# Accumulating transfers issued one product later, and a new order of scans, taps and router, in a fused Mamba and mixture-of-experts layer

### What is the reference?

```python
# B, T, N, DM = 2, 128, 64, 256; DI = 512 channels, DS = 16 states, 4 taps, 8 experts
def _mamba_block(xr, W_in, W_conv, b_conv, W_xproj, W_dt, b_dt, A_log, D_param, W_out):
    xz = xr @ W_in.T
    xp, z = jnp.split(xz, 2, axis=-1)
    xc = lax.conv_general_dilated(...)              # depthwise, 4 taps along T
    u = jax.nn.silu(xc + b_conv[None, :, None]).transpose(0, 2, 1)
    x_dbl = u @ W_xproj.T                           # dt_raw (16), B (16), C (16)
    dt = jax.nn.softplus(dt_raw @ W_dt.T + b_dt)
    def step(h, inps):
        dt_t, B_t, C_t, u_t = inps
        dA = jnp.exp(dt_t[..., None] * A)
        h = h * dA + dt_t[..., None] * B_t[:, None, :] * u_t[..., None]
        y = jnp.einsum('bds,bs->bd', h, C_t)
        return (h, y)
    y = ys.transpose(1, 0, 2) + u * D_param
    return (y * jax.nn.silu(z)) @ W_out.T

x = x + layernorm(_mamba_block(layernorm(x)), gamma, beta)
t = x as (B, T*N, DM)
n = layernorm(t)
w = softmax(mean_over_B(n) @ Wr + br)
y = relu(bn(relu(bn(n @ W1[e])) @ W2[e])) @ Wo[e] + bo[e]     # for each of 8 experts
x = t + sum_e w[:, e] * y[e]
```

### Which lines change?

On GpSimd, `add` is split into its waits (`may_add`) and the issue of the transfer (`add`). The waits for a half come first, then the product of the next half, and then the transfer of the first; the small add on `half_bn` that stood ahead of each transfer is gone, but for one in each group. On VectorE, the two drives of a half stand together ahead of its two scans, with the second tap ahead of the second half and the third tap behind it. The transposes, the router and its softmax move one step earlier, and the first z projection waits for the finished expert weights (`w_done`) and no longer for the logits.

```diff
--- before.py
+++ after.py
@@ -420,7 +420,7 @@
                     if d > 0:
                         pe.wait_ge(zs_ready, DC * k + d)
                     elif mix:
-                        pe.wait_ge(lg_step, LG_STEPS * f + 1)
+                        pe.wait_ge(w_done, f + 1)
                     else:
                         pe.wait_ge(relu_done, DC * (p + 1))
                     in_projection(r_ps[:, :], DI + d * P, x_t[par]).then_inc(z_ps, 1)
@@ -431,7 +431,7 @@
                     expert_part(s, 0)
                     if project and s == 0:
                         turn_x(1)
-                    if mix and s == 11:
+                    if mix and s == 10:
                         turn_t(0)
                     if scan and s >= DS - 2:
                         project_z(2 * (s - (DS - 2)))
@@ -446,9 +446,9 @@
                         project_rows()
                     if project and s in (7, 8):
                         project_dt(2 * (s - 7))
+                    if mix and s == 10:
+                        turn_t(1)
                     if mix and s == 11:
-                        turn_t(1)
-                    if mix and s == 12:
                         route()
                     expert_part(s, 2)
                     if project and s < DC:
@@ -636,7 +636,7 @@
                     if project and s == 10:
                         act.wait_ge(comp_ready, p + 1)
                         act.activation(log[:, :, :], log[:, :, :], ACT.Ln).then_inc(ln_ready, 1)
-                    if mix and s == 13:
+                    if mix and s == 12:
                         act.wait_ge(lg_step, LG_STEPS * f + 3)
                         act.activation(lg[:, :, :], lg[:, :, :], ACT.Exp).then_inc(sm_exp, 1)
                     if project and s == 13:
@@ -723,6 +723,12 @@
                     dve.tensor_tensor_scan(hbuf[s % 2][:, c, :], da[s % 2][:, c, :], dbu_ps[:, c % 2, :], 0.0,
                                            ALU.mult, ALU.add).then_inc(scan_done, 1)
 
+                def advance(s, half):
+                    for c in (2 * half, 2 * half + 1):
+                        drive(s, c)
+                    for c in (2 * half, 2 * half + 1):
+                        step(s, c)
+
                 def low_rows():
                     lo = rows_r[1 - par][HALF:P, :]
                     dve.wait_ge(c_row, p + 1)
@@ -765,34 +771,26 @@
                     weighs = experts and s % 2 == 0
                     due = taps(s - 1) if project and 1 <= s <= DC else ()
                     if scan:
-                        drive(s, 0)
-                        drive(s, 1)
-                        step(s, 0)
-                        step(s, 1)
+                        advance(s, 0)
                     if due:
                         convolve(p, u, *due[0])
                     if weighs:
                         weigh(q, par, s // 2, 1)
                     if project and s == 7:
                         low_rows()
-                    if scan:
-                        drive(s, 2)
                     if due:
                         convolve(p, u, *due[1])
                     if scan:
-                        drive(s, 3)
-                    if due:
-                        convolve(p, u, *due[2])
-                    if scan:
-                        step(s, 2)
-                        step(s, 3)
+                        advance(s, 1)
                     if experts and s % 2 == 1 and s < DS - 1:
                         weigh(q, par, s // 2 + 1, 0)
                     elif mix and s == DS - 1:
                         weigh(f, 1 - par, 0, 0)
+                    if due:
+                        convolve(p, u, *due[2])
                     if mix and s == 12:
                         logits()
-                    if mix and s == 14:
+                    if mix and s == 13:
                         shares()
                     if project and s == 9:
                         compensate()
@@ -844,30 +842,38 @@
                     c = c_s[s % 2][:, :].unsqueeze(1).to_broadcast([P, 2, G])
                     pool.tensor_tensor(h, h, c, ALU.mult).then_inc(hp_done, 1)
 
-                def add(g, into, s, half):
+                def may_add(g, s, half):
                     i = DS * g + s
-                    y, h = into[:, two(half), :], hbuf[s % 2][:, two(half), :]
                     pool.wait_ge(hp_done, 2 * i + 1 + half)
                     if s == 0 and half == 0:
                         pool.wait_ge(skip_ready, g + 1)
                     if s > 0:
                         pool.wait_ge(y_moved[half], 16 * i)
-                    pool.tensor_tensor(half_bn[:, half:half + 1], consts[:, 0, 0:1], consts[:, 0, 0:1], ALU.add)
+
+                def add(into, s, half):
+                    y, h = into[:, two(half), :], hbuf[s % 2][:, two(half), :]
                     pool.dma_start(y, h, accum_op=ALU.add).then_inc(y_moved[half], 16)
 
                 for s in range(DS):
                     half = s % 2
                     if mix and s == 0:
+                        may_add(f, DS - 1, 0)
                         product(f, DS - 1, 1)
-                        add(f, yacc[1 - par], DS - 1, 1)
+                        add(yacc[1 - par], DS - 1, 0)
+                        may_add(f, DS - 1, 1)
+                        pool.tensor_tensor(half_bn[:, 0:1], consts[:, 0, 0:1], consts[:, 0, 0:1], ALU.add)
+                        add(yacc[1 - par], DS - 1, 1)
+                        if scan:
+                            product(k, 0, 0)
                     if mix and s in (0, 1):
                         y, z = yacc[1 - par][:, two(half), :], zs[:, two(half), :]
                         pool.wait_ge(y_moved[half], 16 * DS * (f + 1))
                         pool.wait_ge(zs_ready, DC * f + 2 * half + 2)
                         pool.tensor_tensor(y, y, z, ALU.mult).then_inc(gated, 1)
                     if scan and s > 0:
+                        may_add(k, s - 1, 0)
                         product(k, s - 1, 1)
-                        add(k, yacc[par], s - 1, 1)
+                        add(yacc[par], s - 1, 0)
                     gamma, beta = (row[:, c:c + DM].unsqueeze(1).to_broadcast([P, TILES, DM])
                                    for c in (R_GAMMA, R_BETA))
                     if mix and s == 4:
@@ -894,9 +900,12 @@
                         scale_and_bias(LN_O, f)
                     if ahead and s == 14:
                         scale_and_bias(LN_C, k + 2)
-                    if scan:
+                    if scan and s > 0:
+                        may_add(k, s - 1, 1)
                         product(k, s, 0)
-                        add(k, yacc[par], s, 0)
+                        add(yacc[par], s - 1, 1)
+                    elif scan and not mix:
+                        product(k, 0, 0)
                     if mix and s == 9:
                         scale_and_bias(LN_T, f)
```

### What did one profiled run look like?

The page is one execution under the profiler, slowest core; times in us unless marked ns, Lnnn a source line. Parts: engine busy times, 40 slices in busy tenths (PEclk is TensorE's granted clock), DMA queues, the critical chain, the costliest instruction groups (busy, mean ns, idle before and its releaser), DMA issues.

```text
span 5129.6 us, 55546 instructions
## 1 busy us (share of the span) xinstructions
PE 4197.8 (82%) x13184; PEld 2434.0 (47%) x13184; DVE 4480.0 (87%) x5290; ACT 3556.8 (69%) x6434; POOL 4458.4 (87%) x3768
## 2 busy tenths in 40 slices
PE   3358888888888888888888888888888888888899
PEld 1134544454544454554445544444454444554455
DVE  4989999889988889999989989899999889999961
ACT  4567676777776777776777776777776777776653
POOL 4999898988988998898998989999898998898960
PEclk6579999999999999999999999999999999999999
DMA  4767676767676666676666677666676766676750
GB/s 124 161 140 152 148 151 150 152 135 148 150 153 148 150 139 147 147 153 149 151 138 144 151 151 152 148 141 147 148 152 151 151 138 146 149 155 147 155 120 9
DMA packets 253459, 735.86 MB, mean 143 GB/s; under 512 B 30240, under 2 KB 30512, under 8 KB 252528
## 3 DMA queue, kind: packets, MB, share of 16 engines
q0 software_dynamic: 147456, 536.94, 53.1%
q1 hardware_dynamic: 105584, 194.39, 13.2%
HBM read 176.52 MB, written 17.83 MB: 38 GB/s over the span
## 4 chain that ended last, share of the span: by engine, by line
POOL 60%; issue 17%; DMA 9%; PE 6%; DVE 4%; ACT 3%; POOLq 1%; SPq 0%; DVEq 0%; ACTq 0%
POOL hbuf L845 38%; DMA yacc<-hbuf 9%; POOL yacc L856 6%; POOL half_bn L855 3%; PE f_ps L268 3%; POOL zs L888 3%; POOL dt L892 3%; DVE hbuf L723 2%; POOL yacc L867 2%; POOL ln_scale L830 1%; PE f_ps L302 1%; POOL t_acc L882 1%; POOL o_n L879 1%; DVE dtu L699 1%; PE r_ps L321 1%
## 5 line engine op out<-in xcount | busy, mean ns | idle before, releaser
L845 POOL TENSOR_TENSOR hbuf<-hbuf,c_s 128x1024 f32<-128x1024 f32 x1024 | 2699.6, 2636 | 45.8 <-DVE hbuf L723 27.3
L723 DVE TENSOR_TENSOR_SCAN hbuf<-da,dbu_ps 128x512 f32<-128x512 f32 x2048 | 2381.6, 1204 | 226.7 <-DMA yacc<-hbuf 201.6
L481 ACT ACTIVATE da<-dt,vec 128x508 f32<-128x508 f32 x2048 | 1347.2, 708 | 39.1 <-DVE hbuf L723 22.5
L713 DVE TENSOR_TENSOR dbu_ps<-dtu,b_ps 128x512 f32<-128x512 f32 x2048 | 1319.3, 684 | 39.3 <-issue 31.1
L268 PE MATMUL f_ps<-t_t,w_s 128*128 128x512 f32 x2048 | 1092.7, 668 | 300.4 <-DVE t_acc L681 242.0
L521 ACT ACTIVATE h<-f_ps,bn 128x512 f32<-128x512 f32 x1024 | 783.8, 769 | 660.0 <-PE f_ps L268 657.8
L302 PE MATMUL f_ps<-wo_s,h 128*128 128x256 f32 x4096 | 1060.9, 388 | 0.9 <-ACT h L521 0.9
L856 POOL DMA_DIRECT2D yacc<-hbuf x1024 | 914.8, 893 | 109.8 <-issue 109.3
L268 PE MATMUL f_ps<-h,w_s 128*128 128x512 f32 x2048 | 941.0, 597 | 22.8 <-DVE t_acc L681 21.8
L302 PEld LDWEIGHTS f_ps<-wo_s,h 128*128 128x128 f32 x4096 | 762.4, 197 | 216.9 <-issue 131.6
L268 PEld LDWEIGHTS f_ps<-t_t,w_s 128*128 128x128 f32 x2048 | 410.2, 207 | 808.0 <-issue 398.6
(11 more groups left out here) (88 smaller groups left out, 3821.0 us busy)
## 6 DMA issues: line engine op xcount, KB each, us to landing
yacc<-hbuf POOLq DMA_DIRECT2D x1024, 512.0 KB, 5.7
c_s<-c_hbm SPq DMA_DIRECT2D x512, 256.0 KB, 3.5
x_in<-in_x SPq DMA_DIRECT2D x32, 512.0 KB, 5.5
t_acc<-in_x SPq DMA_DIRECT2D x32, 512.0 KB, 7.5
out_y<-t_acc SPq DMA_DIRECT2D x32, 512.0 KB, 5.8
w_s<-in_w SPq DMA_DIRECT2D x2, 2048.0 KB, 9.8
wo_s<-in_wo SPq DMA_DIRECT2D x1, 2048.0 KB, 16.4
w_in_s<-in_w_in SPq DMA_DIRECT2D x1, 1024.0 KB
```

Source lines behind the costliest of these rows:

```text
L481: ins = act.activation(by_time(da[s % 2][:, d, :], 1), by_time(dt[par][:, d, :], 1), ACT.Exp, scale=a_neg[:, d, s:s + 1])
L713: dve.tensor_tensor(dbu_ps[:, c % 2, :], dtu[par][:, c, :], b_ps[s % 2][:, :], ALU.mult).then_inc(dbu_done, 1)
L723: dve.tensor_tensor_scan(hbuf[s % 2][:, c, :], da[s % 2][:, c, :], dbu_ps[:, c % 2, :], 0.0, ALU.mult, ALU.add).then_inc(scan_done, 1)
L845: pool.tensor_tensor(h, h, c, ALU.mult).then_inc(hp_done, 1)
```

### What were the times without the change?

| | before |
|---|---|
| median of 3 runs | 5131.42 us (5131.06 to 5150.35) |
| profiled execution | 5131.42 us, span 5129.6 us |
| TensorE busy (matmul) | 4197.8 us, 82% |
| VectorE busy | 4480.0 us, 87% |
| ScalarE busy | 3556.8 us, 69% |
| GpSimd busy | 4458.4 us, 87% |
| chain that ended last | POOL 60%, issue 17%, DMA 9%, PE 6%, DVE 4%, ACT 3% |
| mean granted TensorE clock | 0.923 |

### Did it help?

New time over old: 1.0265, so slower.

The changed kernel took 5273.59 us (median of 4 runs, 5265.50 to 5278.98); the kernel before took 5135.51 us beside it. The ratio is 1.0265, 95% interval 1.0244 to 1.0287: slower, by about 138 us.

A forecast was written before the change was run, and what follows sets the result against it. VectorE and GpSimd, both 87% busy and handing each other the state buffers, were taken as the bound. Per group 5 us gained, 3 given back: net 2 us in 32 groups, about 60; 5131 - 60 = 5070 us, range 4940 to 5190.

The forecast's parts named there:

- The last convolution tap moves behind two products and two scans, but TensorE mostly has room for it: On VectorE, the third tap comes later; TensorE was expected to absorb this mostly, and no cost entered the sum.
- The strongest way to the other side: Later last tap holds up TensorE, output projection, norms, VectorE's rows in state 7; 4 us lost a group, 5250 us; slower 0.27.
- The gain of the GpSimd part: Without the small adds ahead of transfers, 5 of VectorE's 6 us of transfer waits in each group should go.
- The 3 us behind the norm: In state 6, the transfer held behind GpSimd's layer norm stop and next product lands late, giving back 3 us a group.
- The chain of at least 8.1 us in a state: GpSimd product of 2.4 us plus transfer of 5.7 us; under the group's 151 us over 16 states, but caps catching up.
- The earlier router is worth little: Transposes, router and softmax one step earlier: claimed to be worth little, with no size given.

### Why was the prediction wrong?

The main cause of the loss is one move: the third convolution tap was put behind the second half's scans on VectorE. (A tap is one of the three VectorE operations that add the shifted terms of the convolution to a chunk.) That move alone, made in the kernel before, took it from 5141.31 to 5288.20 us (ratio 1.0286, 1.0266 to 1.0307), and putting the tap back in the changed kernel lowered the ratio from 1.0265 to 1.0065.

**The step that failed: "The last convolution tap moves behind two products and two scans, but TensorE mostly has room for it".** The prediction forecast a gain of about 60 us, 5070 us, and left this term at nothing. TensorE had room on average (82% busy) but not at this point of its program. The x projection of a chunk writes the bank that the taps of the chunk before still read, and behind the projection in program order stand the experts' matmuls, which VectorE needs for its expert adds. Three x projections (of the second, third and fourth chunk) and the output projection of every group wait for a third tap. The reading of the edit was off too. VectorE's two products (the drives) stood ahead of the third tap before as well. What the tap now stands behind are two scans and, in states 1 and 3, an expert add. State 1 on VectorE in the kernel before (start, us, what):

```profile
2535.07 0.72 DVE L699 SCALAR_TENSOR_TENSOR dtu<-r_ps,vec,dtu 128x508 f32<-128x508 f32 x1
...
2537.55 0.73 DVE L699 SCALAR_TENSOR_TENSOR dtu<-r_ps,vec,dtu 128x500 f32<-128x500 f32 x1
```

The same in the changed kernel:

```profile
2607.87 1.52 DVE L699 SCALAR_TENSOR_TENSOR dtu<-r_ps,vec,dtu 128x508 f32<-128x508 f32 x2 [0.61 <-ACT dtu L552]
...
2613.39 0.73 DVE L699 SCALAR_TENSOR_TENSOR dtu<-r_ps,vec,dtu 128x500 f32<-128x500 f32 x1
```

The third tap began 2.48 us after the first before, and 5.52 us after it in the changed kernel, 3.0 us later. In state 3 it is 3.0 us as well, in states 2 and 4 2.2 us. The third tap of state 4 in the kernel before:

```profile
2566.95 0.73 DVE L699 SCALAR_TENSOR_TENSOR dtu<-r_ps,vec,dtu 128x500 f32<-128x500 f32 x1
```

What TensorE made of it in one group of the kernel before:

```profile
2538.59 1.88 PE L321 MATMUL r_ps<-x_t,w_in_s 128*128 128x512 f32 x4
...
2548.44 1.98 PE L321 MATMUL r_ps<-x_t,w_in_s 128*128 128x512 f32 x4 [0.51 <-DVE dtu L699]
...
2557.64 1.98 PE L321 MATMUL r_ps<-x_t,w_in_s 128*128 128x512 f32 x4 [1.34 <-DVE dtu L699]
...
2568.24 4.14 PE L310 MATMUL r_ps<-w_out_s,yacc 128*128 128x256 f32 x16
```

and in one group of the changed kernel:

```profile
2614.17 1.98 PE L321 MATMUL r_ps<-x_t,w_in_s 128*128 128x512 f32 x4 [1.27 <-DVE dtu L699]
...
2627.78 1.98 PE L321 MATMUL r_ps<-x_t,w_in_s 128*128 128x512 f32 x4 [1.03 <-DVE dtu L699]
...
2637.35 1.98 PE L321 MATMUL r_ps<-x_t,w_in_s 128*128 128x512 f32 x4 [1.71 <-DVE dtu L699]
...
2646.79 5.41 PE L310 MATMUL r_ps<-w_out_s,yacc 128*128 128x256 f32 x16 [2.07 <-DVE dtu L699]
```

The room that TensorE had before can be read here. The third tap of state 1 ended at 2537.55 + 0.73 = 2538.28 and the next x projection started at 2538.59, 0.31 us later. The one of state 4 ended at 2567.68 and the output projection started at 2568.24, 0.56 us later. In states 2 and 3 TensorE stood and waited already (0.51 and 1.34 us). Over all 79 third taps between 1000 and 4000 us of that trace the distance was never over 1.63 us, and the tap moved by 2.2 to 3.0 us. In the changed kernel TensorE waits at all four places.

These waits are 1.85 us in the first group and 6.08 us in the second, 4.2 us more, or 135 us over 32 groups. A sum of waits is not a price, though: putting the tap back gave 103 of the 138 us. Nor is every delay paid in full. The four moves of a group come to about 10 us, and with the tap moved alone a group took 146.9 / 32 = 4.6 us longer. Where the rest was taken up was not traced.

The loss reaches the other engines in two places, and both show with the tap moved alone and again with the tap put back. The statistics of the output norm follow the output projection, and GpSimd's wait for them rose from 156.2 to 255.8 us with the tap moved alone and fell from 271.2 to 171.1 us with the tap put back into the changed kernel. VectorE's wait for the experts' products rose from 266.9 to 344.6 us and fell from 238.8 to 157.5 us. In one group of the changed kernel GpSimd stood 7.21 us for the norm, against 3.92 us before, and VectorE waited 2.33 and 1.46 us for the experts in states 5 and 6, against 0.91 us.

The Trainium skill, in "PSUM — Partial Sum Buffer", section "Engine vs sequencer instructions", says that the queues of ScalarE, VectorE and GpSimd are strict FIFO and that matmuls start and complete in program order. The trace agrees: no expert matmul went ahead of a projection that waited 2.07 us.

The clock of TensorE is no rival: the granted clock was 0.922 with the tap moved alone and 0.923 before.

**The strongest way to the other side was named rightly, and priced too unlikely.** It said that the later last tap holds up TensorE, and with it the output projection, both norms and the rows that VectorE waits for in state 7: 5250 us at 4 us lost in a group (4 us in 32 groups on top of 5131 make 5259), and a chance of 0.27 for slower. The kernel took 5273.59 us. TensorE, the output projection and the wait for the output norm came as named. The end of the chain did not: VectorE's wait for the rows in state 7 stayed as it was (26.7 us before, 28.0 us with the tap moved alone), and it was the experts' products that came late. The upper bound, 5190 us, did not even reach the rival's own time; the range was too narrow for a rival of that chance.

**The gain of the GpSimd part did not come either.** The prediction let 5 of 6 us a group of VectorE's waits for transfers go, and 3 us come back, about 60 us of gain. With the GpSimd change alone (no small adds, each transfer issued behind the next product) the kernel took 5149.61 us against 5141.95, ratio 1.0017 (1.0007 to 1.0027). So even with the tap left in place there was no gain: VectorE's wait for transfers rose from 201.6 to 464.2 us, or by 8.2 us a group. The 3 us behind the norm were nearly right (2.12 us in the changed kernel), but there are more such places. One was missed: at the start of a group a transfer now stands behind two gate products. Timeline of GpSimd in the changed kernel:

```profile
2600.49 2.66 POOL L843 TENSOR_TENSOR hbuf<-hbuf,c_s 128x1024 f32<-128x1024 f32 x1
2604.74 2.35 POOL L872 TENSOR_TENSOR yacc<-yacc,zs 128x1024 f32<-128x1024 f32 x1 [1.59 <-DMA yacc<-hbuf]
2607.28 2.37 POOL L872 TENSOR_TENSOR yacc<-yacc,zs 128x1024 f32<-128x1024 f32 x1 [0.19 <-DMA yacc<-hbuf]
2609.61 2.37 POOL L843 TENSOR_TENSOR hbuf<-hbuf,c_s 128x1024 f32<-128x1024 f32 x1
2611.91 0.87 POOL L855 DMA_DIRECT2D yacc<-hbuf  x1
```

The first product was done at 2600.49 + 2.66 = 2603.15 and its transfer was issued at 2611.91, 8.8 us later; VectorE's scans that needed that buffer again waited 4.07 us. So the removed small adds were paid back in new waits. As a loss that is little: with the tap back in place the changed kernel kept 422.2 us of these waits and was 0.65% slower than before.

**The chain of at least 8.1 us in a state (a product of 2.4 us, then the 5.7 us of a transfer) shows as a wait.** GpSimd waited 419.9 us ahead of its products for the half's last transfer in the changed kernel. What that wait costs by itself is not shown. With it moved behind the product, and the small adds back to carry it, the wait fell to 2.8 us and the kernel took 5258.06 us against 5149.61, with 646.4 us of small adds in it. The whole GpSimd change, this wait included, cost 8 us.

**"The earlier router is worth little" had the wrong sign.** The transposes, the router and its softmax moved one step earlier, and nothing else, cost 0.81% (1.0064 to 1.0098, 5180.07 us against 5141.95). The z projection waited 91.4 us for the finished weights, and the first transpose 232.4 us for the normalised tiles, against 14.2 us before. It is the second cause: 38 us alone, and 33 us are left above the kernel before when the tap is put back into the changed kernel.

The forecast missed by 204 us (5273.59 against 5070). The tap takes 103 us of them in the changed kernel, the router 38 us by itself, and the GpSimd part 68 us: the 60 us that did not come and the 8 us that it cost. But the parts do not add exactly: alone they cost 2.86%, 0.81% and 0.17%, together 3.84%, and the changed kernel lost 2.65%. Which part shelters which is not shown.

### What carries over to other kernels?

When an instruction moves back on an engine, list who waits for it, and measure in the trace before the change how long after its end each waiting instruction starts. That distance is the room, and it can be nothing on an engine that is 18% idle on average. Here it was 1.63 us at most, the move took 2.2 to 3.0 us, and all that stood behind it in program order came late too. Less than half of the delay reached the end, so the distance tells whether a move is safe and not what it costs. A transfer issued behind the next piece of work starts late by everything that stands between, so look for the places where more than the one product stands there. And a range must reach the time of a rival that is given one chance in four.

### What did the runs show of the hardware?

A VectorE operation of two SBUF inputs can take far longer beside GpSimd's work. The subtraction of the row maxima, on 128x16 elements, took 0.17 us at the shortest. In the kernel before it once took 5.52 us, beside two GpSimd multiplications:

```profile
2489.75 5.52 DVE L746 TENSOR_TENSOR lg<-lg,sm 128x16 f32<-128x16 f32 x1
2490.26 2.66 POOL L892 TENSOR_TENSOR dt<-dt,zs 128x1024 f32<-128x1024 f32 x1
2492.56 2.67 POOL L845 TENSOR_TENSOR hbuf<-hbuf,c_s 128x1024 f32<-128x1024 f32 x1
```

Its mean was 1853 ns before, 1342 ns with the GpSimd change, 439 ns with the router change alone, and 6164 ns in the kernel with the small adds behind the products, where those small adds took 632 ns instead of 279. So the small adds alone do not decide it: in the run with the router change they are all there, and the subtraction is short. The product of `dtu` and `dt` (128x2048) took 3175 ns on average in the kernel before, and 2268 to 2291 ns in every group with the GpSimd change. The Trainium skill, "GPSIMD Engine Reference", section "Specifications", says that GpSimd shares its SBUF interfaces with VectorE, with contention for VectorE instructions of two SBUF inputs or in a 2-port mode. The times agree with that, but no run here measured the cause by itself, so that it is this sharing is argued and not shown.
